# A graph layer's start-up order, three tiles moved from picking to gathering, and the place of the last products

## What was changed

The last rounds pick 9 tiles per batch in place of 10, so each of the last three batches gathers 7 tiles in place of 6. VectorE computes the further-window counts (`spans`) right after the first selection, makes its half of batch 1's one-hots after all selections of batch 0, and runs the first products after all selections of batch 1. ScalarE issues the load of the destinations earlier, evicts the hidden layer of batch 1 and the nodes before its one-hot passes for batch 1, and evicts the root term before those for batch 2. TensorE does the root matmuls ahead of the loop. The sync queue holds the picks of batch 2 and the later edge features until `rel` is complete. The products of batch 48 stand in slots 1 and 3 of batch 47 in place of slot 2.

```diff
-PICKS_OF = {..., 10: (9, 9), 11: (10, 10)}
+PICKS_OF = {..., 10: (9, 9), 11: (9, 9)}
@@ sync
-            sp.wait_ge(s_hots, 2)
+            sp.wait_ge(s_rel, 2)
             load_picks(2)
             for c in range(2, EAB):
                 load_features(c)
+            sp.dma_start(more_table.rearrange("(r k) -> r k", k=HALF), span_more[:, :]).then_inc(s_spand, 16)
             load_picks(PIXB)
-            sp.wait_ge(s_spanw, 2)
-            sp.dma_start(more_table.rearrange("(r k) -> r k", k=HALF), span_more[:, :]).then_inc(s_spand, 16)
@@ scalar
             hidden(0)
+            act.dma_start(dst_sb[:, :], dst_edge).then_inc(s_dst, 16)
             act.wait_ge(s_xT, CH)
             ...
-            act.wait_ge(s_row, 1)
-            act.dma_start(dst_sb[:, :], dst_edge).then_inc(s_dst, 16)
             act.dma_start(root_diag[:, :], root_rows).then_inc(s_rootd, 16)
             act.wait_ge(s_small, 2)
-            distances(1)
-            hots(1)
             hidden(1)
             for k, part in enumerate((slice(0, FIRST), slice(FIRST, NT))):
                 act.wait_ge(s_rel, k + 1)
                 nc.scalar.activation(nodes[:, part], base[k][0:1, :], ACT.Copy).then_inc(s_nodes, 1)
+            distances(1)
+            hots(1)
             ...
+            act.wait_ge(s_root, CH)
+            nc.scalar.activation(root_part[:, :, :], pT[:, 0:WINS * C].rearrange("p (w c) -> p w c", c=C),
+                                 ACT.Copy).then_inc(s_rootc, 1)
             distances(2)
             hots(2)
             ...
-                    if n == 0 and j == 0:
-                        act.wait_ge(s_root, CH)
-                        nc.scalar.activation(root_part[:, :, :], pT[:, 0:WINS * C].rearrange("p (w c) -> p w c", c=C),
-                                             ACT.Copy).then_inc(s_rootc, 1)
-                    if n == 0 and j == 4:
+                    if n == 0 and j == 2:
                         act.wait_ge(s_total, 1)
@@ tensor
             for j in range(len(pick_banks(1))):
                 pick(1, j)
+            pe.wait_ge(s_xTc, 1)
+            pe.wait_ge(s_rootd, 16)
+            for k in range(CH):
+                root(k)
             ...
-                    if n == 0 and j == 0:
-                        pe.wait_ge(s_xTc, 1)
-                        pe.wait_ge(s_rootd, 16)
-                        for k in range(CH):
-                            root(k)
-                    if n == 0 and j == 3:
+                    if n == 0 and j == 1:
                         pe.wait_ge(s_rootc, 1)
                         pe.wait_ge(s_spanw, 3)
@@ vector
             select(0, 0)
+            spans()
             dve.wait_ge(s_iotaf, 1)
             ...
-                if j == 2:
-                    hots(1)
+            hots(1)
             for j in range(len(pick_banks(1))):
                 select(1, j)
-                if j == 1:
-                    products(0, 0)
-                if j == 2:
-                    products(0, 1)
-                if j == 3:
-                    spans()
-                    hots(2)
+            products(0, 0)
+            hots(2)
+            products(0, 1)
             ...
-                    for a, at in enumerate((1, 3) if n < NB - 2 else (2, 2)):
+                    for a, at in enumerate((1, 3)):
```

More of the change, by code:

```diff
@@ L43, in span_of @@
     return SPANS[r]
-PICKS_OF = {2: (11, 11), 3: (11, 10), 4: (10, 10), 5: (10, 10), 6: (10, 10), 7: (10, 10), 8: (10, 9), 9: (9, 9), 10: (9, 9), 11: (10, 10)}
+PICKS_OF = {2: (11, 11), 3: (11, 10), 4: (10, 10), 5: (10, 10), 6: (10, 10), 7: (10, 10), 8: (10, 9), 9: (9, 9), 10: (9, 9), 11: (9, 9)}
 PICKS = [PICKS_OF[span_of(n // PER_ROUND)][n % PER_ROUND] for n in range(NB)]
```

## The computation

```python
h = jnp.maximum(_layernorm(x, axis=-1), 0.0)           # 3125 x 16
hid = jax.nn.silu(edge_attr @ W1 + b1)                  # 100000 x 64
We = (hid @ W2 + b2).reshape(-1, 16, 16)
msg = jnp.einsum('ei,eio->eo', h[src], We)
summed = jax.ops.segment_sum(msg, dst, num_segments=3125)
cnt = jax.ops.segment_sum(jnp.ones_like(dst), dst, num_segments=3125)
out = summed / jnp.maximum(cnt, 1.0)[:, None] + h @ root + bias
out = _layernorm(out, ln_w, ln_b)
result = x + jax.nn.silu(out + h)
```

## The kernel as it stood

| | |
|---|---|
| median of 3 runs | 464.83 us (464.4 to 466.91) |
| profiled execution | 464.83 us, span 463.0 us |
| TensorE matmul busy | 436.0 us (94%) |
| VectorE busy | 372.4 us (80%) |
| ScalarE busy | 286.6 us (62%) |
| GpSimd busy | 317.1 us (68%), 296 gathers |
| mean granted TensorE clock | 0.976 of full |

### Profiler output for the unedited kernel

How to read it: one execution, slowest core, us unless ns; L and a number is a source line. 1 busy time by engine, 2 the same in 40 slices (tenths; PEclk the granted TensorE clock), 3 DMA queues, 4 the chain that set the end, 5 groups by cost and what they waited for, 6 DMA issues and landing times.

```text
span 463.0 us, 13638 instructions
## 1 busy us (share of the span) xinstructions
PE 436.0 (94%) x4887; PEld 387.1 (84%) x4887; DVE 372.4 (80%) x1302; ACT 286.6 (62%) x371; POOL 317.1 (68%) x307
## 2 busy tenths in 40 slices
PE   2689999999999999999999999999999999999982
PEld 1579999999999989998998898898888888887672
DVE  6586688888988888888887888978887878886785
ACT  5087566676676767765766676666766667645502
POOL 1577777777777777777777777878777878783000
PEclk9799999999999999999999999999999999999985
DMA  4856545444343443433434334323432330000000
GB/s 147 223 140 162 163 101 139 91 121 119 91 123 106 105 112 88 128 84 105 93 81 105 78 80 105 73 70 82 98 65 59 93 86 14 7 8 4 1 1 18
DMA packets 28393, 41.32 MB, mean 89 GB/s; under 512 B 7721, under 2 KB 13796, under 8 KB 28314
## 3 DMA queue, kind: packets, MB, share of 16 engines
q1 hardware_dynamic: 17668, 36.89, 27.1%
q0 software_dynamic: 9472, 2.44, 6.6%
q10 hardware_dynamic: 1174, 0.96, 0.9%
HBM read 39.57 MB, written 0.69 MB: 87 GB/s over the span
## 4 chain that ended last, share of the span: by engine, by line
PE 87%; DVE 7%; DMA 2%; issue 2%; DVEq 1%; SPq 0%; ACT 0%
PE picked L575 39%; PE sums L596 27%; PE hps L555 11%; PE zps L617 7%; DVE acc L878 2%; PE picked L720 1%; DMA pix<-pick_table 1%; DVE prod L854 1%; DVE acc L1010 1%; DVEq L870 1%; DMA prod<-pick_src 1%; PE sums L676 1%; PE hps L720 0%; DVE mx L827 0%; DVE span_hi L797 0%
## 5 line engine op out<-in xcount | busy, mean ns | idle before, releaser
L402 POOL DMA_INDIRECT mx<-x_table,src_sb x296 | 315.9, 1067 | 102.9 <-issue 89.3
L575 PE MATMUL picked<-pick_hi,hot 128*128 128x208 f16 x976 | 194.5, 254 | 5.5 <-DVE hot L818 4.2
L575 PE MATMUL picked<-pick_lo,hot 128*128 128x208 f16 x976 | 193.7, 254 | 0.0
L596 PE MATMUL sums<-prod,hid 128*65 128x32 f32 (+9 forms) x1568 | 179.5, 252 | 0.2
L827 DVE TENSOR_REDUCE mx<-picked 128x32 f32<-128x416 f32 (+1 forms) x254 | 144.4, 569 | 23.8 <-PE picked L575 21.3
L596 PEld LDWEIGHTS sums<-prod,hid 128*65 128x65 f32 x1568 | 151.2, 138 | 4.2 <-issue 1.8
L445 ACT ACTIVATE s_sb<-sums 65x480 f32<-65x480 f32 (+6 forms) x180 | 95.6, 538 | 80.7 <-PE sums L596 76.1
L878 DVE TENSOR_TENSOR acc<-z_sb,acc 128x2 f32 (+9 forms) x784 | 109.7, 165 | 27.0 <-issue 7.4
L575 PEld LDWEIGHTS picked<-pick_hi,hot 128*128 128x128 f16 x976 | 97.0, 99 | 29.3 <-issue 26.0
L854 DVE TENSOR_TENSOR prod<-mx,within 128x256 f32<-128x256 f32 (+9 forms) x98 | 93.8, 958 | 6.6 <-DMA mx<-x_table,src_sb 6.6
L575 PEld LDWEIGHTS picked<-pick_lo,hot 128*128 128x128 f16 x976 | 95.9, 98 | 2.1 <-issue 0.7
(11 more groups left out here) (95 smaller groups left out, 97.5 us busy)
## 6 DMA issues: line engine op xcount, KB each, us to landing
pix<-pick_table SPq DMA_DIRECT2D x29, 320.0 KB
pix<-pick_table SPq DMA_DIRECT2D x29, 287.5 KB
mx<-x_table,src_sb POOLq DMA_INDIRECT x296
ea<-edge_t SPq DMA_DIRECT2D x48, 66.0 KB
pix<-pick_table SPq DMA_DIRECT2D x9, 352.0 KB
pix<-pick_table SPq DMA_DIRECT2D x11, 288.0 KB
pix<-pick_table SPq DMA_DIRECT2D x9, 316.2 KB
pix<-pick_table SPq DMA_DIRECT2D x11, 258.8 KB
```

The source lines that it names most:

```text
L402: pool.indirect_dma_start(out=mx[:, n % MXB * TB + t, :], out_offset=None, in_=x_table, in_offset=bass.IndirectOffsetOnAxis(ap=src_sb[:, a ...
L575: last = nc.tensor.matmul(to, hot[n % HOTB][:, c, at:at + P], part[:, c, :, :], start=(c == 0 and part is pick_hi), stop=(c == 1 and part ...
L596: last = nc.tensor.matmul(sums[g % SUMB][0:HX, (t - first) * cols:(t - first + 1) * cols], hid[:, n % HB * TB + t, :], product(n)[:, t, :, ...
```

## Measured

Change in run time: +1.0%.

The changed kernel takes 470.36 us (median of 5 runs, 469.04 to 470.90) against 464.83 us before in the same rounds: the ratio is 1.0103, interval 1.0077 to 1.0130, so it is slower by 5.5 us. The forecast was 467.7 us with a range of 465.0 to 470.8.

The account below looks back on a forecast made before the run. TensorE, busy without a gap that matters from about 37 to 419 us, was taken as the bound, so start-up delays carry through: 464.8 + 3.7 + 0.4 - 1.2 = 467.7 us, range 465.0 to 470.8.

Parts of the forecast that it names:

- Slower, through ScalarE's order: Start-up: evictions and nodes first make ScalarE's one-hots ready at about 30.6 (batch 1) and 39.0 us (batch 2); slower, chance 0.62.
- The term for that order: At batch 2's first picks: ready at 39.0 against 34.3 us, less 1.0 for root matmuls already done, a 3.7 us loss.
- the clock drop: In the two new gaps of TensorE: a lower clock there would push the time above 470 us; not in the sum.
- The early load of the destinations: At the first pick loads: it may slow them, adding 0.4 us.
- VectorE's moved span arithmetic: At batch 2's start: moving it off VectorE's path is covered by the 3.7 us loss, with no term of its own.
- The gains: Three picked tiles fewer, at 0.89 us for two: about 1.2 us with the tail, taken off the time.
- The three more gathers: Gather queue's end: about 4 us added after a last gather starting at 418.65; fits once the rest is late.

## Afterwards

### Why the prediction was right in direction and short in size

The measured 470.36 us lies within the stated range, near its upper end. The direction and its cause were forecast; the size was not, and that the range held is in part luck, as two misses went opposite ways.

- **Slower, through ScalarE's order: right, and it is the main cause.** The forecast said that ScalarE would finish its one-hot passes for batches 1 and 2 late, because it first evicts the hidden layer, the nodes and the root term, and that TensorE would wait for each. With only that order (and the root matmuls that it needs ahead of the loop) put into the kernel before, the time went from 464.93 to 471.29 us, 6.4 us, ratio 1.0122 (1.0077 to 1.0167). In the changed kernel TensorE waited until 32.67 and 42.72, each within 0.1 us of the end of ScalarE's passes.

- **The term for that order was mis-sized: 3.7 us was forecast, with that order alone it measured 5.7 at the same place and 7.2 a little later.** The forecast reckoned by the start of batch 2's picks, less the root matmuls (1.0 us) that now lie ahead of them: 39.0 - 34.3 - 1.0. In the kernel with only this order they started at 41.03. ScalarE was ready 1.1 us earlier for batch 1 than forecast, but the 44 pick matmuls of batch 1 took 6.95 us in place of about 4.0, at a granted clock of 0.57 in place of 1.00; the sum had taken them at full speed. After the second wait the clock was down again (0.72 over 6.0 us), which added 1.5 us by 48.86 us. In the changed kernel the 44 matmuls took 5.52 us. The forecast named the clock drop only as a way to exceed 470 us; after waits of 2.9 and 2.4 us it belonged in the sum.

- **The early load of the destinations: 0.4 us was forecast, 1.6 to 2.8 measured.** Issued at 10.65 in place of 14.84, it shares the DMA engines with the picks' rows of batch 0, which landed in 8.01 us in place of 5.55; the first pick went from 18.47 to 20.97. With the load put back alone the changed kernel took 467.58 in place of 470.36 us, TensorE reached its last sums 1.6 us earlier, and the picks of batch 1 still waited for ScalarE.

- **VectorE's moved span arithmetic costs nothing in the changed kernel: right.** It ran at 23.05 to 25.1 us, while TensorE worked on, and its old place, 31.65 to 33.7, was what held the picks of batch 2 for 1.3 us before.

- **The held load of batch 2's picked rows was in no term.** In the changed kernel that costs nothing, as ScalarE comes to these rows at 39.66 without waiting. It is a second loss behind the first: with ScalarE's order and the destinations' load put back, TensorE reached its last sums at 423.37; with the sync queue's order put back too, at 418.77. Most of this step of 4.6 us is clock (0.50 to 0.52 over 10 us with the load held, 1.00 without), seen in one trace of each.

- **The gains: 1.2 us was forecast, 3.8 seen in this trace, and not all of them the change's.** The three picked tiles gave 1.0 us: TensorE was 8.8 us late at 50.44 and 7.8 at its last sums, and the same tail put alone on the kernel before brought these sums 1.03 us earlier. The forecast scaled from a group of two tiles at 0.89 us; most later groups of two take 0.71. VectorE's final additions were only 6.5 us late. These 1.3 us came with the products of batch 48 taken apart (waits of 0.61, 0.96 and 0.60 us between the folds around them became 0.25 and 0.60). From the last sums to the final additions it is 22.7 us in the changed kernel, and 22.7 to 22.8 with any of its start put back as long as no product waits for a gather; it is 24.05 before and 24.03 with ScalarE's order alone, which has the old products. The last 1.5 us is the final matmuls at a higher clock for longer: 34 of them took 5.91 in place of 7.40 us. The run with only ScalarE's order, whose tail is that of before, has part of it too (6.65), so it is not credited to the change.

- **The three more gathers fit once the rest is late: right.** GpSimd's last gather began at 424.15 us, and no product in the changed kernel waited for a gather. Without the late start they don't fit: with the same tail on the kernel before, 67% of the chain that ended last lay on the gathers, and of the 1.03 us from the moved picks 0.66 was left at the final additions; with the start mended in three of its parts, products waited 6.1 us in all for gathers behind 380 us, and the time stayed at 466.03 us.

Put together, in the two traces: the start costs 8.8 us where 4.1 (3.7 + 0.4) was forecast, the rest returns 3.8 where 1.2 was, and the two misses partly cancel: 5.0 us of span and 5.5 us of time against 2.9. The parts don't add as separate costs: with ScalarE's order put back the changed kernel gains only 2.7 us, with the destinations' load too 4.2 us, because the held load of batch 2's rows and then the gathers come next.

### What to carry to other kernels

Before an eviction is placed ahead of work in an in-order engine, ask what that eviction waits for: here a root term that TensorE waited on nowhere before about 46 us stood ahead of one-hots that TensorE could have used from 40.3 us, and ScalarE idled 6.7 us for it. Where a change makes a new wait of TensorE, price the matmuls behind it at the lower clock too, by rows at both levels; here 44 matmuls cost 1.5 and 3.0 us more behind waits of 2.9 us. Before a loss is put down to one wait, ask which wait comes next: here putting the first cause back uncovered a load that was held too long, and behind that the gathers. When two engines both run without gaps to the end, as TensorE and GpSimd here, moving work from one to the other pays little once the chain has changed sides: 0.66 us at the final additions for 1.03 us of matmuls, and no gain in time that the runs bear out.

### What was not expected

- The slow matmuls can cost as much as the wait ahead of them: with ScalarE's order alone, 3.0 us more for the picks of batch 1 (6.95 against about 4.0 us), though they began only 1.7 us late. In the changed kernel the same wait of 2.9 us was followed by 1.5 us more. With ScalarE's order and the destinations' load put back the clock fell behind a wait of 1.1 us, and with the tail alone on the kernel before it stayed at 1.00 behind waits of 1.4 and 1.3 us. So the length of the wait alone doesn't decide what follows it, and no run shows what does.
- The picks of batch 0 took 2.93 us for 16 matmuls in both kernels, but the granted clock over them reads 0.50 before and 1.00 after. In both they start 0.17 us apart, the pace that goes with the lower clock elsewhere (0.09 us at 1.00), so the reading of 1.00 there doesn't fit their pace. No run explains it.
